# Fused cross-attention and switch feed-forward on one core: filler products on TensorE while it waits

## The chip, the core and the metric

The kernel runs on one core of a Trainium2 chip. The metric is the device time of one execution in microseconds. Before the change three executions took 325.19, 324.38 and 323.90 us (median 324.38). The engines are named PE (TensorE), DVE (VectorE), ACT (ScalarE), POOL (GpSimd) and SP (SyncE, which issues most of the DMAs).

## What is computed

Sixteen sequences of 128 tokens with 256 channels pass through a gated attention block (mLSTM form, 8 heads of 32) against a context, and then through a feed-forward layer in which each token goes to one of 8 experts.

```python
# attention: q = layernorm(x), k = v = ctx
ig = [q,k,v] @ igate_kernel + igate_bias ; fg = [q,k,v] @ fgate_kernel + fgate_bias
log_fg = log_sigmoid(fg); cs = cumsum(log_fg)
log_D = tril(cs_i - cs_j) + ig_j ; m = max_j(log_D); D = exp(log_D - m)
C = (q @ k.T / sqrt(32)) * D
h = C / (max(|sum C|, exp(-m)) + 1e-6) @ v
x = x + h * rsqrt(mean(h^2) + 1e-6)              # per head
# feed-forward: t = layernorm(x), one expert of 8 per token
p = softmax(t @ switch_w + switch_b); e = argmax(p)
x = x + p[e] * (gelu(t @ w1[e] + b1[e]) @ w2[e] + b2[e])
```

## The kernel before, in words

Every engine has a program of its own, written out by hand in order, and they meet at semaphores. Nothing reorders the work: what an engine waits for holds up all that stands behind it in its program.

**Opening.** For each of the 16 tiles of 128 tokens DVE and ACT compute the layer norm (`norm_pair`), PE transposes the normed tile and the context tile (`turn`, lines 825 and 828), ACT copies the columns out of the accumulation memory (line 687) and PE forms the gate inputs (`gate`, line 838). DVE's normalising step is line 1088.

**Gating stage.** DVE and ACT form the log forget gates; PE sums them cumulatively and transposes the input gates (lines 862 and 863), DVE scans for the running maximum, PE transposes the result (line 865). DVE splits the values in three parts of bf16, which go to memory and come back in another layout by DMA (lines 503 to 505, and 445 to 447). PE also forms two tiny sums (lines 867 and 874) for the scale of the expert weights.

**Attention.** Two tiles make a pair, and there are 8 pairs. For each tile PE adds mask and exponents (`scores`, lines 883 and 885, one product of 512 columns in bf16 each), ACT takes the exponential (line 723), PE forms the scores (line 893), DVE multiplies (line 1149), and PE forms the values (line 910). Beside it DVE and ACT convert the weights of the 8 experts into pairs of f16 (lines 699, 731 and 1230). After each pair come the norm of the heads, the residual (POOL, lines 566 and 573), and a second layer norm (DVE, line 1214); PE transposes the result (`turn_x1`, line 931), ACT copies it (line 738), and PE forms the router's inputs (`route`, line 919). The turns and routers of the last five pairs come after the attention loop, in a loop of their own.

**Between attention and feed-forward.** DVE turns the router's results into a one-hot table (line 1312). PE counts ranks (lines 964 and 965). DVE places every token (from line 1327 on), POOL multiplies out a table (line 620), and PE picks the tokens for each of 23 tiles (line 970). POOL then gathers rows by indirect DMA (line 627), DVE converts them, and PE turns them (`turn_tokens`, line 982).

**Feed-forward.** 23 tiles of 128 tokens, each with the weights of its expert: `up` (line 995, 48 products of 128 columns for a tile), gelu on ACT (line 803), DVE's split in two f16 halves (lines 1401 and 1404), `down` (line 1014, a product of 512 columns and one of 256 for each of 8 chunks), two tiles behind `up`. Results are added to the output by indirect DMA.

The accumulation memory has 8 banks of 512 columns. Bank 0 holds columns in the opening, exponents in attention, ranks after it, and expert results in feed-forward. Bank 3 holds gate inputs, the weight sum and the scores of the second half, and in feed-forward expert results. Tile `junk` takes the unread output of ACT's squares.

Of the kernel before, what the change touches and what calls it, by code (L numbers as in the profile page):

```python
# [30 lines left out]
P = 128  # L31
# [10 lines left out]
def xattn_ffn_kernel(nc, x, ctx_in, ig_w, ig_b, fg_w, fg_b, sw_w, sw_b, w1, b1, w2, b2, out):  # L42
    B, S, D = x.shape
    E, _, F = w1.shape
    N = B * S
    KC = D // P
# [6 lines left out]
    PAIRS = B // 2  # L53
# [16 lines left out]
    with ExitStack() as stack:  # L70
        def sb(name, shape, dt=F32):
            return stack.enter_context(nc.sbuf_tensor(name, shape, dt))

        def sem(name):
            return stack.enter_context(nc.semaphore(name))

        psum = stack.enter_context(nc.psum_tensor("psum", [P, 8, 512], F32))
# [7 lines left out]
        identb = sb("identb", [P, P], BF16)  # L85
# [3 lines left out]
        mask = sb("mask", [P, G, P], BF16)  # L89
# [50 lines left out]
        junk = r([HALF], F16)  # L140
# [86 lines left out]
        pool_step = sem("pool_step")  # L227
        ident_ready = sem("ident_ready")
        b1_ready = sem("b1_ready")
        heads_scaled = sem("heads_scaled")  # L230
        normed_ready = sem("normed_ready")
        presets_ready = sem("presets_ready")
# [29 lines left out]
        decay_ready = sem("decay_ready")  # L262
# [79 lines left out]
        def windows(v, first, step):  # L342

            return bass.AP(tensor=v.tensor, offset=v.offset + first, ap=[v.ap[0], [step, 3], [1, HD]])
# [468 lines left out]

        @block.tensor
        def _(pe):
            pe.wait_ge(ident_ready, 1)

            def turn(i, q):
# [39 lines left out]

            pe.wait_ge(presets_ready, 1)
            pe.wait_ge(head_rows_ready, 1)  # L860
            pe.wait_ge(log_forget_ready, 1)
            nc.tensor.matmul(cum_ps, log_forget, upto[:], start=True, stop=True)
            nc.tensor.transpose(igt_ps, gates[:, 0, :], ident[:]).then_inc(gates_turned, 1)
            pe.wait_ge(cum_max_ready, 1)
            nc.tensor.transpose(cmt_ps, cum_max, ident[:]).then_inc(cum_max_turned, 1)
            pe.wait_ge(b1_partial_ready, 1)
            nc.tensor.matmul(b1sum_ps, ones32[:], b1_partial[:], start=True, stop=True).then_inc(b1_summed, 1)
            pe.wait_ge(b1_sums_ready, 1)
# [2 lines left out]
            def sums(e):  # L871

                pe.wait_ge(sq_done, 2 * (e + 1))
                return nc.tensor.matmul(logit_ps[:, SUMS:SUMS + 2], ones32[:], partial_sums[:],  # L874
                                        start=True, stop=True)
# [21 lines left out]
            def values(i, q):  # L897

                b = 2 * i + q
                pe.wait_ge(product_ready, KC * (b + 1))
                pe.wait_ge(v_in[q], 16 * (i + 1))
                if not (isinstance(b, int) and b < 2):
                    pe.wait_ge(heads_scaled, i)
                for h in range(NH):
                    halfway = (D - HD * h) // 2
                    moving = windows(v_tile[:, q, :], HD * h, halfway)
                    target = windows(head_ps[q], HD * h, (ROW_SUM + 2 * h - HD * h) // 2)
                    last = nc.tensor.matmul(target, decay[:, q, P * h:P * (h + 1)], moving,  # L910
                                            start=True, stop=True)
                last.then_inc(heads_done, 1)

            def route(j):

                pe.wait_ge(ncols_ready, j + 1)
                for q in range(2):
                    for k in range(KC):
                        last = nc.tensor.matmul(  # L919
                            logit_ps[:, GW * q:GW * (q + 1)],  # L920
                            normed_cols[:, D * q + P * k:D * q + P * (k + 1)],
                            router_w[:, k, :], start=(k == 0), stop=(k == KC - 1))
                return last

            def turn_x1(j):
                pe.wait_ge(normed_ready, j + 1)
                if not (isinstance(j, int) and j == 0):
                    pe.wait_ge(ncols_ready, j)
                for q in range(2):
                    for k in range(KC):  # L930
                        last = nc.tensor.transpose(ncols_ps[:, D * q + P * k:D * q + P * (k + 1)],  # L931
                                                   normed_of(j)[:, q, P * k:P * (k + 1)], ident[:])
                last.then_inc(ncols_done, 1)

            def attention(i):
                scores(i, 0)
                if has(i, 1, PAIRS):
                    pe.wait_ge(logits_read, i)
                if has(i, 5, PAIRS):
                    route(i - 5)  # L940
                if has(i, 1, PAIRS):
                    sums(i).then_inc(logits_done, 1)
                if has(i, 4, PAIRS):
                    turn_x1(i - 4)
                if has(i, 1, PAIRS):
                    values(i - 1, 1)
                scores(i, 1)
                values(i, 0)

            sums(0).then_inc(logits_done, 1)  # L950
            for i in range(PAIRS):
                attention(i)


            values(PAIRS - 1, 1)
            for j in range(PAIRS - 5, PAIRS):
                pe.wait_ge(logits_read, j + 5)
                route(j).then_inc(logits_done, 1)
                if j + 1 < PAIRS:
                    turn_x1(j + 1)  # L960


            pe.wait_ge(onehot_ready, 1)
            nc.tensor.matmul(rank_ps, before[:], onehot_b, start=True, stop=True)
            nc.tensor.matmul(total_ps, onesb[:], onehot_b, start=True, stop=True).then_inc(ranks_done, 1)
            pe.wait_ge(spread_ready, 1)
            for h in range(2):
                pe.wait_ge(at_place_ready, h + 1)
                for b in range(B // 2 * h, B // 2 * (h + 1)):
                    last = nc.tensor.matmul(chosen_ps, at_place[:, b, :], spread[:, b, :, :].rearrange("p v s -> p (v s)"),  # L970
                                            start=(b == 0), stop=(b == B - 1))
            last.then_inc(chosen_done, 1)
            pe.wait_ge(route_ready, 1)
            pe.wait_ge(lo_ready, 2 * E)

# [72 lines left out]
        def _(dve):  # L1048
            steps = {}

            def link(sem_, ins):
# [2 lines left out]
                ins.then_inc(sem_, 1)  # L1054
                dve.wait_ge(sem_, steps[sem_.name])

            nc.vector.memset(router_w[:, :, E:], 0.0)
            nc.vector.memset(gate_w[:, :, 2 * NH:], 0.0)

# [414 lines left out]
```

## Time and profile before

| | us |
|---|---|
| median of three executions | 324.38 |
| the profiled execution | 324.51 |
| its span | 322.8 |
| PE busy | 267.5 |
| DVE busy | 244.5 |
| ACT busy | 181.4 |
| POOL busy | 136.6 |

The profiler records one execution. Its page cuts the span into 40 equal slices of 8.07 us and gives for each the busy tenths of every engine and the clock that TensorE was granted; the trace gives the same for any stretch and lists each instruction. In a row of the time-ordered view the first number is the start in us from the start of the span, the second how long it took; what stands in square brackets is how long the engine had been idle and what ended the wait. PEld is TensorE's loading of the stationary side, which overlaps with the products. Ends of products are modelled, since products are pipelined: the distance between two starts tells what one costs in a stream.

### The profile page before, as it was taken

The numbers are of one execution on the slowest core, as the hardware profiler recorded it, in microseconds if no ns is written. First come the engines' busy times: TensorE is split into PE (matmuls) and PEld (weight loads), VectorE is DVE, ScalarE is ACT, GpSimd is POOL, SyncE is SP. The second block draws the span as 40 slices with busy tenths as digits, with TensorE's granted clock in tenths as the row PEclk, the third lists the DMA queues.
The fourth block names the chain that finished last, engine by engine and source line by source line (L and its number), as shares of the span: only waits on it lengthen the run. The fifth ranks groups of instructions, "written<-read, shape, count | busy, mean of one in ns | idle before, by whom it ended". The sixth has DMA issues, their size and how long they took to land.

```text
span 322.8 us, 7946 instructions
## 1 busy us (share of the span) xinstructions
PE 267.5 (83%) x2277; PEld 197.7 (61%) x2277; DVE 244.5 (76%) x613; ACT 181.4 (56%) x353; POOL 136.6 (42%) x155
## 2 busy tenths in 40 slices
PE   2998399998979899777211999999999999999990
PEld 1997136654636475566201967777777777777760
DVE  3772556999999989966794478878788888878761
ACT  5555595999998977722100544554445545554430
POOL 7400016487456646044045323644535446233243
PEclk9999569999999899955555799999999999999997
DMA  6899496678541561102701512232222222212100
GB/s 151 279 339 338 139 325 201 199 228 292 212 142 44 186 197 41 49 32 92 233 2 49 198 35 33 40 60 35 40 43 35 44 44 33 43 19 27 18 9 0
DMA packets 30708, 36.50 MB, mean 113 GB/s; under 512 B 6017, under 2 KB 26689, under 8 KB 30545
## 3 DMA queue, kind: packets, MB, share of 16 engines
q1 hardware_dynamic: 23824, 29.80, 27.9%
q0 software_dynamic: 4416, 5.12, 9.5%
q10 hardware_dynamic: 2432, 1.11, 1.2%
q8 instruction: 22, 0.36, 0.5%
q14 instruction: 14, 0.11, 0.1%
HBM read 28.48 MB, written 8.45 MB: 114 GB/s over the span
## 4 chain that ended last, share of the span: by engine, by line
PE 59%; DVE 19%; issue 11%; DMA 4%; ACT 3%; DVEq 1%; POOLq 1%; POOL 0%; ACTq 0%; SPq 0%
PE psum L995 19%; PE psum L1014 18%; PE psum L838 5%; PE psum L893 4%; DVE shared L1149 4%; PE psum L919 2%; PE psum L910 2%; PE psum L982 2%; DVE shared L1354 2%; DVE shared L1214 1%; PE psum L825 1%; PE psum L828 1%; DVE stat L1198 1%; PE psum L931 1%; DMA rows<-in_x_dram 1%
## 5 line engine op out<-in xcount | busy, mean ns | idle before, releaser
L803 ACT ACTIVATE shared<-psum,b_cols,gelu_scale 128x128 f32<-128x128 f32 x184 | 69.2, 457 | 83.6 <-PE psum L995 83.6
L995 PE MATMUL psum<-shared,weights 128*128 128x128 f16 x1104 | 93.3, 222 | 1.6 <-DVE shared L1394 1.6
L995 PEld LDWEIGHTS psum<-shared,weights 128*128 x1104 | 78.6, 99 | 25.4 <-issue 3.4
L1014 PE MATMUL psum<-weights,shared 128*128 x368 | 87.6, 327 | 1.0 <-issue 0.3
L640 POOL DMA_INDIRECT out_dram<-shared,scatter_now x23 | 41.3, 1795 | 66.4 <-DVE shared L1424 66.4
L585 POOL COPY shared<-weights 32x256 f32<-32x256 f32 x48 | 24.6, 513 | 43.7 <-PE psum L893 40.2
L1230 DVE SCALAR_TENSOR_TENSOR weights<-weights,weight_scale 128x2048 f16<-128x2048 f32 (+1 forms) x16 | 37.5, 2345 | 2.8 <-ACT weights L731 2.4
L910 PEld LDWEIGHTS psum<-shared 128*128 128x128 f32 x256 | 30.1, 192 | 10.1 <-issue 7.6
L1404 DVE SCALAR_TENSOR_TENSOR shared<-shared,hidden_scale 128x512 f16<-128x512 f32 x46 | 34.5, 751 | 1.6
L910 PE MATMUL psum<-shared 128*128 128x96 f32 x256 | 31.5, 276 | 4.9 <-DVE shared L1149 2.4
L731 ACT ACTIVATE weights<-weights,weight_scale 128x2048 f16<-128x2048 f32 (+1 forms) x16 | 32.0, 1998 | 4.7 <-DVE weight_scale L1244 4.7
L699 ACT ACTIVATE shared<-weights 128x2048 f16<-128x2048 f32 (+1 forms) x16 | 30.5, 1906 | 1.5 <-PE psum L874 1.5
L1401 DVE TENSOR_SCALAR shared<-shared,hidden_scale 128x512 f16<-128x512 f32 x46 | 22.6, 491 | 11.4 <-ACT shared L803 11.4
L1014 PEld LDWEIGHTS psum<-weights,shared 128*128 128x128 f16 x368 | 26.7, 98 | 7.1 <-issue 1.8
L566 POOL TENSOR_TENSOR shared<-shared,head_rms 128x512 f32<-128x512 f32 x8 | 16.5, 2068 | 28.6 <-ACT head_rms L753 28.6
L893 PE MATMUL psum<-shared,weights 128*128 128x512 f32 x48 | 25.3, 652 | 2.0 <-DVE shared L1149 1.5
L627 POOL DMA_INDIRECT shared<-normed_dram,gather_now x19 | 19.9, 1048 | 14.2 <-DVE shared L1387 9.6
L1149 DVE SCALAR_TENSOR_TENSOR shared<-psum,shared 128x512 f32<-128x512 f32 x32 | 20.8, 681 | 4.6 <-PE psum L893 4.6
L1416 DVE SCALAR_TENSOR_TENSOR shared<-psum,y_scale,shared 128x256 f32<-128x256 f32 x23 | 11.1, 484 | 10.6 <-PE psum L1014 9.2
L723 ACT ACTIVATE shared<-psum 128x512 f32<-128x512 f32 x32 | 17.4, 588 | 2.7 <-PE psum L885 2.2
L838 PE MATMUL psum<-shared,weights 128*128 128x96 f32 x128 | 17.5, 284 | 0.0
L919 PEld LDWEIGHTS psum<-router_w,shared 128*128 128x128 f32 x64 | 12.7, 289 | 7.4 <-issue 7.4
(180 smaller groups left out, 357.3 us busy)
## 6 DMA issues: line engine op xcount, KB each, us to landing
weights<-in_L_ffn_w_dram SPq DMA_DIRECT2D x16, 1024.0 KB, 7.6
rows<-in_x_dram SPq DMA_DIRECT2D x8, 256.0 KB, 5.7
shared<-in_ctx_dram SPq DMA_DIRECT2D x8, 256.0 KB, 5.5
shared<-in_ctx_dram SPq DMA_DIRECT2D x16, 128.0 KB, 2.2
normed_dram<-shared SPq DMA_DIRECT2D x8, 256.0 KB, 2.1
out_dram<-rows SPq DMA_DIRECT2D x1, 2048.0 KB, 7.9
late_dram<-weights ACTq DMA_DIRECT2D x4, 256.0 KB, 6.1
shared<-late_dram SPq DMA_DIRECT2D x4, 256.0 KB, 6.5
```

Of the source, the lines that this page charges most:

```text
L640: pool.indirect_dma_start(out=out_f, out_offset=bass.IndirectOffsetOnAxis(ap=scatter_now[:, u:u + 1], axis=0), in_=y_tile[:, u % 2, :], in ...
L699: nc.scalar.activation(junk, raw(e)[:, HALF * j:HALF * (j + 1)], ACT.Square, accum_out=partial_sums[:, j:j + 1]).then_inc(sq_done, 1)
L731: nc.scalar.activation(part(e, W1HI + HALF * h, HALF), raw(e)[:, HALF * h:HALF * (h + 1)], ACT.Copy, scale=scale_of(e, h)).then_inc(hi_rea ...
L803: ins = nc.scalar.activation(hidden[:, q, P * c:P * (c + 1)], hidden_ps[q][c // 4][:, P * (c % 4):P * (c % 4 + 1)], ACT.Gelu_apprx_tanh, b ...
L838: last = nc.tensor.matmul(gates_ps[q][:, 0:GW], columns_of(t)[:, P * k:P * (k + 1)], gate_w[:, k, :], start=(k == 0), stop=(k == 2 * KC - 1))
L893: nc.tensor.matmul(score_ps[k], columns_at(b)[:, D + P * k:D + P * (k + 1)], q_diag[:, b % 2, G * P * k:G * P * (k + 1)], start=True, stop ...
L910: last = nc.tensor.matmul(target, decay[:, q, P * h:P * (h + 1)], moving, start=True, stop=True)
L995: last = nc.tensor.matmul(hidden_ps[q][c // 4][:, P * (c % 4):P * (c % 4 + 1)], part(e, w_at + F * k + P * c, P), tok_cols[:, q, P * (KC * ...
L1014: last = nc.tensor.matmul(out_, hid16[:, q, FC * P * j + P * c:FC * P * j + P * (c + 1)], w, start=(c == 0 and j == 0), stop=(c == FC - 1 ...
L1149: nc.vector.scalar_tensor_tensor(half, score_ps[k], HD ** -0.5, half, ALU.mult, ALU.mult).then_inc(product_ready, 1)
L1230: nc.vector.scalar_tensor_tensor(part(e, W1LO + HALF * h, HALF), raw(e)[:, HALF * h:HALF * (h + 1)], scale_of(e, h), part(e, W1HI + HALF * ...
L1404: nc.vector.scalar_tensor_tensor(hid16[:, q, FC * P + a:FC * P + b], hidden[:, q, a:b], hidden_scale[:, ds(e, 1)], hid16[:, q, a:b], ALU.m ...
```

## The change

A function on PE issues products whose results nobody reads. `keep_busy` issues n of them into a bank with given operands; `idle` uses the bf16 identity as the stationary side and the attention mask (512 columns of bf16) as the moving side. Every one writes a whole bank. Eleven come before anything else on PE, with the `junk` tile on both sides; for them DVE clears 512 columns of `junk` ahead of its other work, and PE waits for that on a new semaphore. In the gating stage 4, 5 and 9 stand ahead of three waits, and 9 more ahead of the attention loop, all into bank 0. After the attention loop 6 stand ahead of the last values, behind an added wait for all of ACT's exponentials, and 0, 4, 7, 4 and 4 ahead of the last five routers. Then 10 stand ahead of the wait for the one-hot table, 42 ahead of the wait for POOL's table and 22 ahead of the wait for the routing, into bank 3. In all 137 products are added; no other instruction is moved or taken away.

```diff
--- before.py
+++ after.py
@@ -227,6 +227,7 @@
         pool_step = sem("pool_step")
         ident_ready = sem("ident_ready")
         b1_ready = sem("b1_ready")
+        spare_ready = sem("spare_ready")
         heads_scaled = sem("heads_scaled")
         normed_ready = sem("normed_ready")
         presets_ready = sem("presets_ready")
@@ -813,6 +814,16 @@
 
         @block.tensor
         def _(pe):
+            def keep_busy(n, bank, stationary, moving):
+
+                for _ in range(n):
+                    nc.tensor.matmul(psum[:, bank, :], stationary, moving, start=True, stop=True)
+
+            def idle(n, bank):
+                keep_busy(n, bank, identb[:], mask[:].rearrange("p g s -> p (g s)"))
+
+            pe.wait_ge(spare_ready, 1)
+            keep_busy(11, 0, junk[:, 0:P], junk[:, 0:4 * P])
             pe.wait_ge(ident_ready, 1)
 
             def turn(i, q):
@@ -858,11 +869,14 @@
 
             pe.wait_ge(presets_ready, 1)
             pe.wait_ge(head_rows_ready, 1)
+            idle(4, 0)
             pe.wait_ge(log_forget_ready, 1)
             nc.tensor.matmul(cum_ps, log_forget, upto[:], start=True, stop=True)
             nc.tensor.transpose(igt_ps, gates[:, 0, :], ident[:]).then_inc(gates_turned, 1)
+            idle(5, 0)
             pe.wait_ge(cum_max_ready, 1)
             nc.tensor.transpose(cmt_ps, cum_max, ident[:]).then_inc(cum_max_turned, 1)
+            idle(9, 0)
             pe.wait_ge(b1_partial_ready, 1)
             nc.tensor.matmul(b1sum_ps, ones32[:], b1_partial[:], start=True, stop=True).then_inc(b1_summed, 1)
             pe.wait_ge(b1_sums_ready, 1)
@@ -948,21 +962,27 @@
                 values(i, 0)
 
             sums(0).then_inc(logits_done, 1)
+            idle(9, 0)
             for i in range(PAIRS):
                 attention(i)
 
 
+            pe.wait_ge(decay_ready, KC * B)
+            idle(6, 0)
             values(PAIRS - 1, 1)
-            for j in range(PAIRS - 5, PAIRS):
+            for j, n in zip(range(PAIRS - 5, PAIRS), (0, 4, 7, 4, 4)):
+                idle(n, 0)
                 pe.wait_ge(logits_read, j + 5)
                 route(j).then_inc(logits_done, 1)
                 if j + 1 < PAIRS:
                     turn_x1(j + 1)
 
 
+            idle(10, 3)
             pe.wait_ge(onehot_ready, 1)
             nc.tensor.matmul(rank_ps, before[:], onehot_b, start=True, stop=True)
             nc.tensor.matmul(total_ps, onesb[:], onehot_b, start=True, stop=True).then_inc(ranks_done, 1)
+            idle(42, 3)
             pe.wait_ge(spread_ready, 1)
             for h in range(2):
                 pe.wait_ge(at_place_ready, h + 1)
@@ -970,6 +990,7 @@
                     last = nc.tensor.matmul(chosen_ps, at_place[:, b, :], spread[:, b, :, :].rearrange("p v s -> p (v s)"),
                                             start=(b == 0), stop=(b == B - 1))
             last.then_inc(chosen_done, 1)
+            idle(22, 3)
             pe.wait_ge(route_ready, 1)
             pe.wait_ge(lo_ready, 2 * E)
 
@@ -1054,6 +1075,7 @@
                 ins.then_inc(sem_, 1)
                 dve.wait_ge(sem_, steps[sem_.name])
 
+            nc.vector.memset(junk[:, 0:4 * P], 0.0).then_inc(spare_ready, 1)
             nc.vector.memset(router_w[:, :, E:], 0.0)
             nc.vector.memset(gate_w[:, :, 2 * NH:], 0.0)
 
```

## Rows read from the trace of the kernel before

**Rows 1.** The page: its clock line (40 slices) and chain by engine.
```profile
PEclk9999569999999899955555799999999999999997
...
PE 59%; DVE 19%; issue 11%; DMA 4%; ACT 3%; DVEq 1%; POOLq 1%; POOL 0%; ACTq 0%; SPq 0%
```
**Rows 2.** By stretch: us, length, PE PEld DVE ACT POOL busy, PEclk, DMA share, GB/s.
```profile
31.00:32.00 1.00, 0.27 (x1) 0.30 (x2) 0.29 (x1) 1.00 (x2) 0.00 (x0) 0.80 1.08 401
137.00:138.00 1.00, 1.00 (x9) 1.00 (x8) 1.00 (x1) 0.19 (x1) 1.00 (x1) 0.71 0.00 0
181.00:182.00 1.00, 1.00 (x14) 1.00 (x13) 0.42 (x1) 0.91 (x3) 0.00 (x0) 0.60 0.38 135
183.00:184.00 1.00, 1.00 (x19) 0.93 (x16) 0.41 (x1) 1.00 (x4) 0.00 (x0) 1.00 0.97 410
```
**Rows 3.** In order of time, opening: start, us, engine, line, operation, idle before.
```profile
0.92 0.20 DVE L1057 MEMSET router_w<- 128x176 f32 x1 [0.78 <-PEq L1461]
...
8.20 1.99 PE L838 MATMUL psum<-shared,weights 128*128 128x96 f32 x8
...
9.44 0.83 DVE L1088 TENSOR_SCALAR shared<-rows,moments 128x256 f32<-128x256 f32 x2 [0.60 <-ACT moments L673]
...
12.29 1.03 PE L838 MATMUL psum<-shared,weights 128*128 128x96 f32 x8
```
**Rows 4.** In order of time, gating stage.
```profile
31.73 0.77 PE L862 MATMUL psum<-upto,shared 128*128 128x128 f32 x2 [1.49 <-DVE shared L1118]
...
37.80 0.59 PE L874 MATMUL psum<-partial_sums,ones 128*128 128x2 f32 x2 [0.26 <-DVE b_sums L1140]
...
39.89 0.61 PE L883 MATMUL psum<-mask,identb 128*128 128x512 bf16 x1 [1.50 <-DMA shared<-decay_dram]
```
**Rows 5.** The chain that ended last, first pairs of attention: start, us, what.
```profile
45.60 0.22 PE psum L883
...
48.69 1.76 PE psum L910 x16
...
58.79 1.27 issue
```
**Rows 6.** In order of time, products of 512 columns at full clock.
```profile
60.63 0.38 PE L885 MATMUL psum<-shared 15*128 15x512 bf16 x1
60.95 0.39 PE L883 MATMUL psum<-mask,identb 128*128 128x512 bf16 x1
...
187.37 0.50 PE L1014 MATMUL psum<-weights,shared 128*128 x2
...
187.71 0.50 PE L995 MATMUL psum<-shared,weights 128*128 128x128 f16 x6
```
**Rows 7.** In order of time, routers, turns and the last normalising.
```profile
124.87 1.03 PE L919 MATMUL psum<-router_w,shared 128*128 128x96 f32 x8
...
125.90 0.64 PE L931 MATMUL psum<-ident,shared 128*128 128x128 f32 x4
...
139.28 1.06 PE L931 MATMUL psum<-ident,shared 128*128 128x128 f32 x4
...
150.03 0.74 DVE L1214 TENSOR_SCALAR shared<-rows,moments 128x256 f32<-128x256 f32 x2 [0.98 <-ACT moments L673]
...
153.34 2.00 PE L919 MATMUL psum<-router_w,shared 128*128 128x96 f32 x8 [0.78 <-ACT shared L738]
```
**Rows 8.** In order of time, ranks read, tokens placed, first turn of tokens.
```profile
159.09 0.23 DVE L1327 COPY shared<-psum 128x128 f32<-128x128 f32 x1
...
168.47 0.82 PE L970 MATMUL psum<-shared 128*128 128x96 f16 x8 [10.32 <-POOL shared L620]
...
175.74 0.61 PE L982 MATMUL psum<-ident,shared 128*128 128x128 f16 x4 [5.37 <-DVE shared L1387]
```
**Rows 9.** In order of time, start of feed-forward.
```profile
177.48 3.38 PE L995 MATMUL psum<-shared,weights 128*128 128x128 f16 x30 [1.14 <-DVE shared L1394]
...
182.74 2.95 ACT L803 ACTIVATE shared<-psum,b_cols,gelu_scale 128x128 f32<-128x128 f32 x8 [0.83 <-PE psum L995]
```

## The prediction

> **What bounds the kernel now.** I read the page first: TensorE (PE) is busy 83% of the span, carries 59% of the chain of waits, and its clock line shows three stretches at half speed, one of them long [rows 1]. Then I read the granted clock microsecond by microsecond [rows 2]. It stands at 1.00 (2.4 GHz) or 0.50 (1.2 GHz) and nothing else, so a mixed microsecond dates the step. Row 31 has 0.80: the clock fell at 31.6. Row 137 has 0.71: it fell at 137.4. Row 181 has 0.60: it rose at 181.8. Ahead of each fall the engine had been waiting for others, ahead of the rise it had worked without a pause from 177.5. In the opening the profile writes 1.00, but durations tell otherwise: eight gate products take 1.99 us at 8.20 and 1.03 at 12.29 [rows 3], so the first five microseconds of work ran at half speed too.
>
> The kernel has four kinds of stretch. The opening (to 30 us) is bound by PE once it runs. The gating stage (30 to 40) is a chain of small DVE and ACT steps with PE round trips, at half clock. The first pairs of attention (40 to 59) are a solid PE chain, the first 5.7 us of it at half clock; from 58.79 the chain goes over to DVE [rows 5]. Between attention and feed-forward (137 to 177) PE's short jobs lie between long DVE and POOL work, all at half clock. Feed-forward (177 to the end) is PE without a gap.
>
> **Opening, 11 products.** DVE gets one memset (512 columns of f16) ahead of its others; the one it now begins with, at 0.92, takes 0.20 [rows 3], so PE can start near 1.3. DVE idles until its first input lands at 4.0, which hides it; without that cover it costs 0.3. Eleven products at a half-clock spacing of 0.43 (512 columns at 1.2 GHz) to 0.53 (the 0.32 found below, with its 512 columns at half the clock) end between 6.0 and 7.2, against a first real transpose at 6.33; the clock should rise among them and bring the end under 6.3. The real work then starts at full clock. The gate group at 8.20 would save 0.96, but its gain is lost: DVE's normalising of the next tiles begins only at 9.44, after ACT's rstd [rows 3], and the next turn needs it. Behind 9.44 one turn (four transposes, 0.42 less by [rows 7]) and the part of one gate group that still ran at half speed remain. Bounds 0 and 1.8; I take 0.55.
>
> **Gating stage, 4 + 5 + 9 products, and 9 before attention.** Price of one product of 512 columns at full clock: this very product, with the mask as moving side, is followed by the next after 0.32 (60.63 to 60.95), with 0.10 of weight load exposed behind a stationary side of other height (15 rows); in feed-forward 512 and 256 columns together take 0.34, or 0.227 per 512 [rows 6]. The fillers repeat one full-height stationary side, as feed-forward does, so I take 0.227, and keep 0.32 for the range. Then 4 take 0.91 in a wait of 1.49 (the one that ends at 31.73 [rows 4]), 5 and 9 lie in two waits of the same kind (1.1 and 2.0 us of filler), and the nine ahead of attention take 2.04 between the sums at 37.80 and the scores at 39.89, which wait for a DMA [rows 4]; that last gap becomes 2.2 long, because both sums in it shorten. So they fit, the last with 0.1 to spare. If the clock is held, the cumulative sum and the transpose behind it (0.77 for the first two passes [rows 4], 1.0 in all) halve: 0.5 off the path to the store of the decays and so off 39.89. The two tiny products at 37 and 37.8 (0.59 [rows 4]) shorten by 0.3 each, off ACT's path to the first weight split, which therefore does not become the bound. Bounds 0 and 0.7; I take 0.5.
>
> The Trainium skill has a rule that weighs between these two prices (page "TensorE: Matmul & The Clock Gate", section "Back-to-back issue gap"): products of 512 columns follow each other every N/2.4 + 2.5 ns, some 216 ns, and every N/1.2 at half clock. By it the 42 fillers below would take 9.1 us, by my price 9.5, by the attention row 13.3. The row of feed-forward agrees with the page, the attention row doesn't.
>
> **First pair of attention.** The chain of scores for the first tile runs from 39.89 to 45.60, 5.71 us at half clock; the same products for the second tile run from 45.60 to 48.69, 3.09 us at full clock [rows 4, 5]. That is 2.6 off. It survives: PE stays the chain until 58.79 [rows 5], and ACT, which also has the first splits and squares in this stretch, waits for PE twice within it. If ACT were the bound the gain would be 1.3. Bounds 1.3 and 2.7; I take 2.6.
>
> **Between attention and feed-forward.** Eight router products take 2.00 at half clock and 1.03 at full, four transposes 1.06 and 0.64 [rows 7]: 0.97 and 0.42 less. On the path lie, first, the router group of pair 3 and the turn of pair 4 (139.28), together 1.35 off, on which DVE waits. Then come the turn and router of pair 6 and of pair 7: 2.78 off if only PE counted. But the turn of pair 7 needs DVE's normalising, which runs 150.03 to 150.77 and moves up only by 0.38, with ACT's work ahead of it; so that turn starts 1.1 earlier, not 1.39, and 0.42 and 0.97 come behind it: 2.5. Sum 3.85. The last router group ends at 155.35 [rows 7], and DVE, which has ten small scale steps ahead of reading it, stood waiting for PE there. The fillers of 4 (0.91) lie in the waits for ACT's copy (0.6 and the latencies around it, about 0.9), 6 and 7 in longer ones. The 10 run while DVE makes the one-hot table (2.3 us of filler against 2.4); if late by less than 1 us they cost nothing, as DVE reads the ranks only at 159.09 [rows 8].
>
> **42 and 22 products.** 42 take 9.5 us in a wait of 10.32 that POOL's product ends; 22 take 5.0 in a wait of 5.37 for the gathered rows [rows 8]. Both fit, by 0.8 and 0.4; there the path is DVE, POOL and DMA, and PE's own small products hide beside them, so nothing is gained. At 0.32 each they would overrun by 3.1 and 1.7, at 0.43 (half clock) by 7.6 and 4.0.
>
> **Start of feed-forward.** Thirty products took 3.38 at half clock, 0.113 each [rows 9]; at full clock 19 start in a microsecond, 0.053 each [rows 2]. From 177.48 to 181.8 PE did in 4.3 us what takes 2.0: 2.3 off. ACT waits for PE there (0.83 at 182.74 [rows 9]) and feed-forward is PE-bound behind it, so all of it reaches the end. Bounds 1.0 and 2.6.
>
> **Sum.** 0.55 + 0.5 + 2.6 + 3.85 + 2.3 = 9.8. I give back 0.4 for fillers that end a little after what they wait for (some ten blocks, a few hundredths each). The profiled execution took 324.51 (span 322.8 and 1.7 around it): 324.51 - 9.4 = 315.1. It lies 0.1 above the median of 324.38, so the forecast stands at 315.1.
>
> **Rivals.** (a) The clock falls in the tail of attention in spite of the fillers. Between the router of pair 5 and the turn of pair 6 there are waits of some 1.3 us on either side with little between, much like what stood ahead of the fall at 137.4. Then the 2.5 us of pairs 6 and 7 are lost, and fillers at 0.43 delay the last two routers by some 0.8 each; the dense work soon brings the clock back. Time about 319. For it: the clock fell in the middle of attention too, in the fourteenth slice [rows 1], with PE busy for most of the slice. (b) The filler costs 0.32. Then the 42, the 22 and the 9 overrun by 3.1, 1.7 and 0.8, and the fours by 0.3 each: some 6.4 back, 321.5. (c) ACT or DVE bounds the first pairs: 1.3 less, 316.4. (d) The other side: the 42 meet a half clock and keep it, since products that nobody reads don't lift it. Then they run at 0.43: 7.6 + 4.0 over in the two long blocks alone, the nine ahead of attention 1.8 over, and no gain anywhere: 338. It decides as soon as one filler costs over 0.25 us, where the 42 outlast their wait. Against it: real products of the same size at 1.2 GHz brought the clock back by 45.60 [rows 5]. (e) The change doesn't do what it says, the clock falls and rises as before, and the fillers stay in the gaps: 324.5. The prices leave little room for that.
>
> **Chances.** Forecast 0.55, (a) 0.17, (b) 0.08, (c) 0.10, (d) 0.05, (e) 0.05. Range 312.5 to 321.5: below, the upper bounds of the terms; above, (a), (b) and (c). A measurement of this kernel tells some 0.5% (1.6 us) from no change. Faster by over 0.5%: 0.90, from the forecast and (a) to (c); within it: 0.05, case (e); slower: 0.05, case (d).
>
> **What would show it.** The clock line of the page should be full from the start to the end, save perhaps one fall in mid-attention. The gate group near 8 us takes about 1.0; scores begin near 38.9 and the second tile's near 42; the last router group ends near 148.4 on the new time axis; PE's wait ahead of the placing products shrinks from 10.3 to under 1 with POOL still named as what ends it; feed-forward's first 30 products take under 2 us. Fillers more than 0.25 us apart, a placing product that starts when the fillers end and not when POOL ends, or a clock at 0.50 in the 42 would make the prediction wrong.

## The result and the profile after

The changed kernel takes 321.1 us in the median of eight executions (318.67 to 323.45), the kernel before 324.81 on the same chip (323.60 to 325.59). The ratio is 0.9899, with a 95% interval from 0.9870 to 0.9927: 1.0% faster, some 3.3 us, where 9.4 were forecast. The direction was right, the size was not: about a third of the forecast's gain came. That the time still lies inside the range, just under its upper edge of 321.5, is luck: rival (b) set that edge with fillers at 0.32 us, and no filler cost that.

The profiled execution is the fastest of the eight: 318.67 us, span 316.9. So the profile flatters the change by some 2.4 us, and why it does is part of the answer. Where a later paragraph speaks of a usual execution, it is one of 321.74 us. This is the page of the changed kernel: PE's row and the clock line, in 40 slices of 7.92 us.

```profile
PE 286.8 (90%) x2414; PEld 200.4 (63%) x2414; DVE 244.6 (77%) x614; ACT 181.5 (57%) x353; POOL 139.0 (44%) x155
...
PEclk9999999999999999997999999999999999999996
```

Where [rows 1] had three stretches at half clock there is one notch left, in slice 19. The fillers do what they are made for in most places. Next, the same execution in order of time (start, us, engine, line; L820 is the filler, L897, L907 and L924 are lines 883, 893 and 910 of before, L849 is 838, L933 is 919, L990 is 970, L1016 is 995).

```profile
1.26 4.87 PE L820 MATMUL psum<-shared 128*128 128x512 f16 x11 [1.26 <-DVE shared L1078]
...
8.07 1.10 PE L849 MATMUL psum<-shared,weights 128*128 128x96 f32 x8 [0.34 <-ACT weights L688]
...
36.50 2.10 PE L820 MATMUL psum<-mask,identb 128*128 128x512 bf16 x9
...
38.53 0.39 PE L897 MATMUL psum<-mask,identb 128*128 128x512 bf16 x1
...
41.62 0.38 PE L897 MATMUL psum<-mask,identb 128*128 128x512 bf16 x1
...
48.49 0.39 PE L897 MATMUL psum<-mask,identb 128*128 128x512 bf16 x1 [1.86 <-DMA shared<-decay_dram]
...
141.93 1.10 PE L933 MATMUL psum<-router_w,shared 128*128 128x96 f32 x8 [1.83 <-ACT shared L739]
...
152.77 9.23 PE L820 MATMUL psum<-mask,identb 128*128 128x512 bf16 x42
...
163.35 0.52 PE L990 MATMUL psum<-shared 128*128 128x96 f16 x8 [1.36 <-POOL shared L621]
...
172.29 2.64 PE L1016 MATMUL psum<-shared,weights 128*128 128x128 f16 x30 [1.22 <-DVE shared L1416]
```

Read it from the top. The gate group at 8.07 takes 1.10 us against 1.99 [rows 3]. Scores of the first tile start at 38.53 against 39.89 [rows 4], those of the second at 41.62 against 45.44 (the chain of [rows 5] counts them from 45.60): 3.8 us ahead, close to the forecast's 3.6. And then comes a row that has no counterpart before: at 48.49, for the third tile, PE has stood idle for 1.86 us, and what ended it is the DMA that brings the exponents. The 42 fillers take 9.23 us and end ahead of POOL's table, which still ends the wait (1.36 us, for 10.32 in [rows 8]). Feed-forward's first 30 products take 2.64 us where [rows 9] had 3.38, and 1.6 was forecast.

SyncE's queue in the same execution shows what the exponents stood behind.

```profile
38.16 0.91 SPq L430 DMA_DIRECT2D weights<-in_L_ffn_w_dram  x2
39.12 1.09 SPq L457 DMA_DIRECT2D shared<-late_dram  x2
40.26 0.32 SPq L446 DMA_DIRECT2D shared<-negmax_dram  x1
40.62 0.31 SPq L448 DMA_DIRECT2D shared<-decay_dram  x1
```

Two transfers of 1 MB and two of 256 KB are issued ahead of two of 6 KB, and the small ones land 7.8 us after their issue: the last update of their semaphore comes at 48.45. In the trace of the kernel before, the same two are issued at 42.13 and 42.44, the last update comes at 50.35, and PE loads the stationary side of the third tile at 50.39:

```profile
50.39 0.10 PEld L883 LDWEIGHTS psum<-mask,identb 128*128 128x128 bf16 x1
```

So they had landed, with 0.04 us to spare. The change moves their issue and their landing up by 1.8 to 1.9 us, and PE by twice as much.

The one notch in the clock, by stretches of 4 us (the last three numbers are clock, DMA share, GB/s), lies behind the wait at 141.93 and before the turn of pair 6:

```profile
140.00:144.00 4.00, 1.20 (x9) 0.97 (x8) 3.23 (x8) 1.51 (x5) 2.38 (x3) 0.95 0.00 0
144.00:148.00 4.00, 3.82 (x19) 2.85 (x20) 1.98 (x9) 0.98 (x3) 1.49 (x6) 0.63 0.18 66
```

It fell at about 143.6 and was back at 147.0; PE was busy for 1.2 of the 4 us that end just behind the fall. That is rival (a), in its place, though at a smaller price.

### The profile page after: what moved, and what is told of

Same layout as the page of the kernel before. It is cut to its first block, busy times and chain, and to the rows that moved or that the text cites. A ratio compares the mean times of both kernels' runs of the same rounds, so it can differ in the third digit from the quotient of the medians.

```text
span 316.9 us, 8221 instructions
## 1 busy us (share of the span) xinstructions
PE 286.8 (90%) x2414; PEld 200.4 (63%) x2414; DVE 244.6 (77%) x614; ACT 181.5 (57%) x353; POOL 139.0 (44%) x155
## 4 chain that ended last, share of the span: by engine, by line
PE 57%; DVE 19%; issue 11%; DMA 5%; ACT 4%; SPq 1%; POOLq 1%; DVEq 0%; POOL 0%; ACTq 0%
PE psum L1016 21%; PE psum L1035 19%; PE psum L849 4%; DVE shared L1171 4%; DMA shared<-decay_dram 2%; PE psum L907 2%; PE psum L820 2%; PE psum L1003 2%; DVE shared L1376 2%; DVE shared L1236 1%; PE psum L933 1%; PE psum L836 1%; PE psum L924 1%; ACT weights L732 1%; ACT shared L700 1%
## 5 line engine op out<-in xcount | busy, mean ns | idle before, releaser
L1016 PE MATMUL psum<-shared,weights 128*128 128x128 f16 x1104 | 93.3, 220 | 1.4 <-DVE shared L1416 1.2
L1016 PEld LDWEIGHTS psum<-shared,weights 128*128 x1104 | 77.6, 98 | 26.0 <-issue 3.1
L924 PEld LDWEIGHTS psum<-shared 128*128 128x128 f32 x256 | 30.0, 192 | 9.5 <-issue 7.9
L924 PE MATMUL psum<-shared 128*128 128x96 f32 x256 | 31.5, 276 | 3.6 <-DVE shared L1199 2.4
L820 PE MATMUL psum<-mask,identb 128*128 128x512 bf16 x126 | 30.0, 387 | 0.0
L907 PE MATMUL psum<-shared,weights 128*128 128x512 f32 x48 | 23.7, 617 | 2.2 <-DVE shared L1171 1.5
L820 PEld LDWEIGHTS psum<-mask,identb 128*128 128x128 bf16 x126 | 12.5, 101 | 12.5 <-issue 0.6
```

Source lines behind the costliest of these rows:

```text
L820: nc.tensor.matmul(psum[:, bank, :], stationary, moving, start=True, stop=True)
L907: nc.tensor.matmul(score_ps[k], columns_at(b)[:, D + P * k:D + P * (k + 1)], q_diag[:, b % 2, G * P * k:G * P * (k + 1)], start=True, stop ...
L1016: last = nc.tensor.matmul(hidden_ps[q][c // 4][:, P * (c % 4):P * (c % 4 + 1)], part(e, w_at + F * k + P * c, P), tok_cols[:, q, P * (KC * ...
```

## The experiments

All times are medians against the kernel before in the same session on the same chip. The ratio to the kernel before is estimated from the single executions, so it can differ a little from that of the two medians; it has a 95% interval, in brackets, and the gains in us are taken from it. First the change was cut into four parts, each alone.

**Opening only.**
Against the kernel before (the definitions of `keep_busy` and `idle` left out, as in the next three):
```diff
+pe.wait_ge(spare_ready, 1)
+keep_busy(11, 0, junk[:, 0:P], junk[:, 0:4 * P])
...
+nc.vector.memset(junk[:, 0:4 * P], 0.0).then_inc(spare_ready, 1)
```


> Of the change only the 11 products ahead of the first turn (with DVE's memset); all other fillers are left out. Theory (each stretch gives what the profiles show in it): the opening ends 0.8 us earlier and nothing later takes it back, so 0.8 us below before. Rival 1 (the transfer of the exponents for the third tile bounds the first pairs): its issue moves with the opening, so still 0.8. Rival 2 (the opening's gain is taken back by a clock that falls elsewhere as often as before or more): within 0.4 of before. The trace should show the gate group near 8 us at 1.1 instead of 2.0 us.


Measured: 323.57 against 324.79, ratio 0.998 (0.9953 to 1.0007), some 0.7 us. In size that is the theory's 0.8, but the interval reaches to no change. The profiled execution (325.06, one of the slower ones) adds something that the sum had not counted: the clock, brought up early, fell again within the opening.

```profile
7.74 1.10 PE L849 MATMUL psum<-shared,weights 128*128 128x96 f32 x8 [0.34 <-ACT weights L688]
10.14 0.44 PE L836 MATMUL psum<-ident,shared 128*128 128x128 f32 x2 [1.29 <-DVE shared L1100]
...
12.88 1.72 PE L849 MATMUL psum<-shared,weights 128*128 128x96 f32 x8
14.44 0.38 PE L836 MATMUL psum<-ident,shared 128*128 128x128 f32 x2
14.66 0.38 PE L839 MATMUL psum<-ident,shared 128*128 128x128 f32 x2
14.88 1.03 PE L849 MATMUL psum<-shared,weights 128*128 128x96 f32 x8
```
A gate group takes 1.10, then, behind a wait of 1.29 for DVE, 1.72, then 1.03. The clock was down from 10.9 to 14.3, and the opening ended at 31.25, 1.3 us later than in the profile before. Early full clock does not stay by itself: in this execution it is as rival 2 says. The median sides with the theory, without deciding it.

**Gating stage and ahead of attention only.**
```diff
+idle(4, 0)
...
+idle(5, 0)
...
+idle(9, 0)
...
 sums(0).then_inc(logits_done, 1)
+idle(9, 0)
```


> Of the change only the 4, 5 and 9 products in the gating stage and the 9 ahead of attention. Theory (the exponents of the third tile land behind the weight transfer): scores of the first tile end 3.1 us earlier than before, but PE then stands 1.5 to 2 us ahead of the third tile for the exponents' DMA, and what is left is 1.1 to 1.6 us. Rival (the forecast's term): all 3.1 us reach the end. Rival 2: a clock fall moves in elsewhere and the total is within 0.5 of before.


Measured: 323.47, ratio 0.9975 (0.9949 to 1.0001), 0.8 us; the 3.1 us of the forecast are excluded, the theory's 1.1 to 1.6 and rival 2 are not. In its profile PE waits 2.60 us for the exponents' DMA, goes on with the third tile at 50.42, and the clock then falls at 52.0. The last tile's values start at 135.65, to the hundredth as in the profile of the kernel before. What the first tile gained is gone within two tiles.

**Router chain only.**
```diff
+pe.wait_ge(decay_ready, KC * B)
+idle(6, 0)
 values(PAIRS - 1, 1)
-for j in range(PAIRS - 5, PAIRS):
+for j, n in zip(range(PAIRS - 5, PAIRS), (0, 4, 7, 4, 4)):
+    idle(n, 0)
...
+idle(10, 3)
```


> Of the change only the 6 products ahead of the last values, the 0, 4, 7, 4 and 4 ahead of the routers and the 10 ahead of the one-hot wait. Theory (the clock still falls between the router of pair 5 and the turn of pair 6, where nothing fills the wait): 1.5 to 2.5 us below before. Rival (the forecast's term, clock held throughout): 3.85 below. Rival 2 (cold fillers hold the routers up): 0 to 1 below.


Measured: 322.39, ratio 0.9935 (0.9899 to 0.997), 2.1 us. The theory holds; its profile has the clock down from 145.3 to 152.1. The forecast's 3.85 is outside the interval.

**The 42 and 22 only.**
```diff
+idle(42, 3)
...
+idle(22, 3)
```


> Of the change only the 42 products ahead of the placing products and the 22 ahead of the first turn of tokens, entered at half clock. Theory (feed-forward's first products are bound by how fast TensorE's queue takes them, 0.088 us each, not by the array): 0.8 us gained there, and the 42, of which some 10 to 16 run at 0.427 before the clock rises, end 0.5 to 2 us after POOL's table: in sum 0.3 below to 1.2 above before. Rival (the forecast's 0.053 each): 2.3 gained, in sum 0.3 to 1.8 below before.


Measured: 324.57, ratio 1.0009 (0.9984 to 1.0035): nothing. That is inside the theory's range, in which a gain and a loss nearly cancel; of the rival's 0.3 to 1.8 below before, all beyond 0.5 is excluded. The block is entered at half clock, takes 11.3 us instead of 9.2, and the placing products start when it is over, not when POOL ends (164.25 + 3.82 = 168.07):

```profile
158.02 11.27 PE L819 MATMUL psum<-mask,identb 128*128 128x512 bf16 x41 [0.22 <-issue]
164.25 3.82 POOL L620 TENSOR_TENSOR shared<-shared 128x1536 f16<-128x1536 f16 x1 [15.46 <-DVE shared L1358]
169.13 0.84 PE L979 MATMUL psum<-shared 128*128 128x96 f16 x16
```
The four parts sum to 0.7 + 0.8 + 2.1 - 0.3 = 3.3 us, the change's own 3.3. Each part is known to some 0.8 to 1.1 us either way, so the sum agrees with parts that do not act on each other, and cannot exclude that they do by a microsecond or so.

**The changed kernel again.** No edit.


> The changed kernel once more, beside the next ones on the same chip. Theory (its executions differ by where the clock falls, since the waits left open each bring a fall in some executions and not in others): again 3 to 4 us below before, executions spread over 4 us or more, and the profiled one shows its falls behind the wait of the third tile (48 us) or between the routers of pairs 5 and 6 (142 us). Rival (the spread has nothing to do with the clock): times do not go with the mean granted clock of the executions.


Measured: 321.74 (320.19 to 323.88), ratio 0.9907 (0.9876 to 0.9939). Its profile (321.74) shows what a usual execution looks like. At the third tile:

```profile
49.31 0.39 PE L899 MATMUL psum<-shared 15*128 15x512 bf16 x1 [2.42 <-DMA shared<-decay_dram]
49.63 0.61 PE L897 MATMUL psum<-mask,identb 128*128 128x512 bf16 x1
50.17 0.60 PE L899 MATMUL psum<-shared 15*128 15x512 bf16 x1
50.70 3.78 PE L907 MATMUL psum<-shared,weights 128*128 128x512 f32 x4
```
The wait for the exponents' DMA is 2.42 us, and the clock falls 0.3 us behind it: the products before the fall take 0.39, those behind it 0.61, and the scores 3.78 where the profile above had 1.98. By the clock rows it was down from 49.6 to 56.4. The fastest execution went through a wait of 1.86 us there without a fall. From the second tile to the last one's values it is 3.2 us longer here, the router chain (which had no fall this time) is 0.9 shorter, and feed-forward, with a fall from 175.9 to 179.3, 0.5 longer: in sum 3.1 between the two spans. The mean clocks of the first eight executions order the same way at their ends: 0.985 for the fastest (318.67), 0.972 for the two slowest (323.02 and 323.45), 0.975 to 0.980 for the five at 321.

**Exponents ahead of the weights.** Same fillers.
```diff
-for j in range(2): weight_load(2, j)
-for q in range(2): late_load(LATE + q)
-for i in range(1, PAIRS + 4): attention(i)       # attention(1) began with exponent_loads(1, 0)
+weight_load(2, 0)
+exponent_loads(1, 0)
+weight_load(2, 1)
+for i in range(1, PAIRS + 4):
+    attention(i)
+    if i == 1:
+        for q in range(2): late_load(LATE + q)
```


> The changed kernel, with the exponents of the third tile issued behind the first half of the third expert's weights and ahead of its second half, and the two loads of late columns moved behind the next pair's issues. Theory (those exponents land behind 2.5 MB and hold TensorE up by 1.9 us at 48.5, and the wait lets the clock fall in some executions): the third tile starts near 46 and the time is 1.5 to 2.5 us below the changed kernel, so 5 to 6 below before. Rival 1 (ACT and DVE bound the first pairs as well): under 0.7 us better than the changed kernel. Rival 2 (the weights now land late): ACT waits for the third expert's second half near 53 and the time is as before or worse.


Measured: 318.0 (317.46 to 320.12), ratio 0.9796 (0.9761 to 0.9832), against 0.9907 for the changed kernel in the same session: intervals apart, and 3.6 us better. The theory's mechanism holds and its price of 1.5 to 2.5 was too low. From the second tile's scores to the last tile's values it is 89.4 us in this profile, 91.3 in the fastest execution of the changed kernel (the wait, and no fall) and 94.5 in the usual one (the wait and the fall): some 2 us for the wait and 3 for the fall. The edit moves the two late loads too, so it shows that what stood ahead in the queue held the exponents up, and not which transfer. PE goes through the third tile without a wait (the record of its first product is missing):

```profile
46.93 0.39 PE L902 MATMUL psum<-shared 15*128 15x512 bf16 x1
47.25 0.39 PE L900 MATMUL psum<-mask,identb 128*128 128x512 bf16 x1
```
The clock holds through attention to 141.5. Over all profiles: with the wait for the exponents open, the clock fell in it or within 2.2 us behind it in five of six (all but the fastest execution); in the three profiles with the wait closed it never did.

**The same order of DMAs in the kernel before.** The diff is that of the last, without fillers.


> The kernel before, with the same order of DMAs and no fillers. Theory (TensorE itself is the bound up to 58 us there, the exponents land in time for it): within 0.5 us of before. Rival (the transfer held the kernel before up too): 1 us or more below before.


Measured: 325.15 against 324.86, ratio 1.0003 (0.9979 to 1.0027). Nothing, as the theory says: a gain of 1 us, the rival's least, is excluded. PE was a bound in its own right before, and an earlier transfer alone gives nothing; behind the fillers it gives 3.6 us. This is the control that tells the two apart.

**Five more fillers ahead of the turn of pair 6.**
```diff
 if j + 1 < PAIRS:
+    if j == PAIRS - 3: idle(5, 0)
     turn_x1(j + 1)
```


> The changed kernel with 5 more fillers, between the router of pair 5 and the turn of pair 6, where TensorE waits 1.2 us for DVE. Theory (the clock falls there because two waits with 1 us of thin work between them stand close together): no fall between 136 and 160 us in the profile, router chain 1 us shorter, and 0.5 to 1.5 us below the changed kernel. Rival (the wait of 1.8 us behind the seven fillers alone brings the fall): the clock still falls at 142 to 146 and the time is that of the changed kernel within 0.3.


Measured: 321.51, ratio 0.989 (0.9851 to 0.993): not told apart from the changed kernel, but the interval holds the rival's nothing and the theory's 0.5 to 1.5 alike. Its profile has no fall between 136 and 160, as the theory says, but it has one at 49.4, at the third tile's wait and others at 124.5 and 168.9. As the changed kernel's second profile had no fall in the router chain either, one profile proves little here. All profiles together say more: with the router fillers in and this wait left open, the clock fell in the router chain in five of six; with the wait filled (here and in the last two versions below), in none of three.

**Expert number as a constant in the first two feed-forward tiles.** The two tiles take expert 0 whatever the routing.
```diff
-e_up = expert(s)
+e_up = expert(s) if s >= 2 else 0
```


> The changed kernel, with the expert number of the first two feed-forward tiles written as the constant 0 in the up products instead of read from a register; these tiles' results are then those of expert 0 whatever the routing. Theory (TensorE's sequencer bounds those products: an address computation of 46 ns stands ahead of every one or two of them, one in 0.124 us, where the clock is full): no address computation in those two tiles, a product in 0.055 to 0.065, up of tile 2 starts 1 to 2 us sooner after up of tile 0 than the 8.8 us of the changed kernel, and 0.8 to 1.6 us come off the time. Rival (the weights' loads at 96 ns or the array bound it): 0.088 per product stays, and the time stays within 0.3.


Measured: 320.65, ratio 0.9878 (0.9841 to 0.9915); by the time alone not apart from the changed kernel, but its profile is plain.

```profile
173.69 1.85 PE L1016 MATMUL psum<-shared,weights 128*128 128x128 f16 x30 [0.56 <-DVE shared L1416]
```
Thirty products take 1.85 us, and not 2.64. From the first product of tile 0 to the first of tile 2 it is 7.3 us, against 8.8 (9.3 before), and from there to the end nothing changes; the last 1.3 of the 7.3 are a wait for DVE, so DVE is the next bound. The theory's account of the trace holds: at full clock those products were bound by PE's sequencer. Its 0.8 to 1.6 us off the time is not confirmed by the interval. The trace of the changed kernel lists, in each of these two tiles, an address computation of 46 ns ahead of every one or two products, mostly one in 0.124 us, and 0.088 us per product (0.082 to 0.086 between starts); here they are gone. The changed kernel's row for this line (duration in ns min/median/max, first and last start):

```profile
L1016 PEldq FUSED_REGOPS  x736: 46/46/46, 172.2 to 302.6; - x184
```

**Without the 42 and the 22.**
```diff
-idle(42, 3)
-idle(22, 3)
```


> The changed kernel without the 42 and the 22 products, all other fillers kept. Theory (the wait of 10 us lets the clock fall, but PE's work there lies beside DVE, POOL and DMA, and feed-forward's start is bound by the sequencer): feed-forward starts at half clock and the time is 0.4 to 0.9 us above the changed kernel. Rival 1 (the forecast's term): 2.3 us above. Rival 2 (the two blocks cost as much as they give): equal within 0.2.


Measured: 322.13, ratio 0.991 (0.9874 to 0.9945), against 0.9899 and 0.9907 for the changed kernel. 64 of the 137 products have no effect that can be measured; the forecast's 2.3 is excluded, while the theory's 0.4 to 0.9 and rival 2 can't be told apart. The thirty products then take 3.38 again, at half clock, as in [rows 9].

**The two repairs together.** The exponents as above, and the five more fillers.


> The changed kernel with both the earlier exponents of the third tile and the 5 fillers between the router of pair 5 and the turn of pair 6. Theory (the two are independent, the second keeps the clock in the router chain in more executions): 0.3 to 1 us below the one with the exponents alone, so 6.5 to 7.5 below before. Rival (the 5 fillers do nothing): as the exponents alone, 6.6 below before.


Measured: 317.4 (316.61 to 317.71), ratio 0.9773 (0.974 to 0.9805): 7.4 us below before, and executions within 1.1 us of each other where the changed kernel's lie 4.8 apart. It beats both kernels. Against the exponents alone (0.9796, in another session) it is 0.7 us, which the intervals don't settle. Its clock line has one small notch, at the start of feed-forward:

```profile
PEclk9999999999999999999998999999999999999997
```

**More of the same.** The exponents ahead of both halves of the weights, 14 fillers for 7, and 3 in the opening.
```diff
-weight_load(2, 0)
 exponent_loads(1, 0)
+weight_load(2, 0)
 weight_load(2, 1)
...
-(0, 4, 7, 4, 4)
+(0, 4, 14, 4, 4)
...
 gate(i, 0)
+if i == 0: keep_busy(3, 7, junk[:, 0:P], junk[:, 0:4 * P])
```


> As the last, with the exponents of the third tile ahead of both halves of the third expert's weights, 14 instead of 7 fillers behind the turn of pair 5, and 3 more products behind the first gate group of the opening, into the bank that is free there. Theory (each closes a wait behind which some execution showed a fall, and the third tile starts another 0.5 us earlier): 7 to 8.5 us below before, and executions closer together. Rival (the weights of the third expert now land too late for ACT, near 50 us): 0.5 us or more above the last.


Measured: 317.63, ratio 0.9775 (0.9743 to 0.9807): the same as the last. A miss; no part of it is worth having. The third tile starts at 47.23, where it was 47.19 in the last version, so the half of the weights had not stood in its way. Two falls (60.0 and 121.5) came in attention, which has no fillers, and one at 172.7, at the start of feed-forward.

## Why the prediction was wrong, step by step

The starts of the same instructions cut each profiled execution into stretches (us): the opening to the transpose of the biases, the gating stage to the first tile's scores, the first tile to the second, the second tile to the values of the last, from there to the reading of the last logits, to the first product of feed-forward, and to the end. "Both repairs" is the version with the exponents ahead and five more fillers.

| | before | changed, fastest | changed, usual | both repairs |
|---|---|---|---|---|
| opening | 29.97 | 29.11 | 29.23 | 29.63 |
| gating stage | 9.92 | 9.42 | 9.55 | 9.62 |
| first tile | 5.55 | 3.09 | 3.10 | 3.10 |
| rest of attention | 90.21 | 91.29 | 94.46 | 89.56 |
| router chain | 19.73 | 17.37 | 16.47 | 16.47 |
| placing and gathering | 22.10 | 22.01 | 22.07 | 21.96 |
| feed-forward | 145.29 | 144.62 | 145.11 | 145.10 |

- **Opening, 0.55.** Nothing speaks against it: 0.3 to 0.9 in the profiles of the table, 0.7 for the part alone, whose interval reaches zero. That the clock could fall again within the opening was not foreseen.
- **Gating stage, 0.5.** Right: 0.3 to 0.5. All four blocks fitted their waits; the nine ahead of attention took 2.10 us and ended with the DMA.
- **Filler price, 0.227.** Right: 42 in 9.23, 0.22 each. The attention row's 0.32 was the wrong neighbour, and rival (b) falls. The Trainium skill's N/2.4 + 2.5 ns, some 216 ns (page "TensorE: Matmul & The Clock Gate", section "Back-to-back issue gap"), agrees with the trace: from start to start the 42 take 0.216 us each ((9.23 - 0.39)/41). The section gives that gap for a product by itself, and some 131 ns for a stream with weight loads; these 42, each with its weight load, are at the 216 and not at the 131, and the measurement decides.
- **First pair of attention, 2.6, "it survives".** The first half is right: 5.55 to 3.10. The second half is the step that failed. I read "PE stays the chain until 58.79" [rows 5] as leave for PE to move up by 3 us, and asked whether ACT could follow, but not whether the transfers could. The exponents landed 0.04 us before PE needed them, so of PE's advance only what their issue moved up could be kept. The rest of attention grew by 1.1 us in the fastest execution and 4.3 in the usual one: the wait of 1.9 to 2.4 us for the exponents, and in most profiles a clock fall behind this wait, which the change itself had made. (The 90.21 of the kernel before holds a fall too, from 110.1 to 113.5.) With the transfer out of the way the stretch is 89.56. From the third tile's start to the last one's values it is then 84.7 us; the four profiles of kernels that don't hold the clock in gating, and have no fall in mid-attention, have 84.1 to 84.3 there. So even then some 0.5 us are taken back; which of ACT's and DVE's waits take them was not tested. That is of the kind of rival (c), at less than half of its 1.3.
- **Router chain, 3.85.** The mechanism was right, and the size is 3.3 where the clock holds (16.47), 2.4 where it falls for a while. Rival (a) is real, but costs some 1 us and not 4: the clock is back after 3.4 us, and the routers of pairs 6 and 7 run at full clock. The part alone gave 2.1. Where the remaining 0.6 of the 3.85 went was not traced.
- **42 and 22, nothing.** Right: they fit, and gain nothing by themselves. Entered cold, they overrun by 1.1 us.
- **Start of feed-forward, 2.3.** Mis-sized: 0.2 to 0.7 in the profiles. I took 0.053 us per product from the microsecond behind the rise of the clock [rows 2]. In that microsecond the array was working off a backlog that the sequencer had built while the array ran at half clock; the row shows the array's speed and not the stream's. The trace of the kernel before has it, by the products and address computations of line 995 up to 182 us and up to 184 us:

```profile
L995 PE MATMUL psum<-shared,weights x41: 219/314/314, 177.5 to 182.0; 128*128 128x128 f16 x41
L995 PEldq FUSED_REGOPS  x34: 46/46/46, 177.4 to 181.9; - x34
...
L995 PE MATMUL psum<-shared,weights x74: 219/246/314, 177.5 to 184.0; 128*128 128x128 f16 x74
L995 PEldq FUSED_REGOPS  x50: 46/46/46, 177.4 to 183.9; - x50
```

  A tile has 32 computations for 48 products. So 34 are good for 51 products where 41 had started, and 50 for 75 where 74 had: the sequencer was ten products ahead, and 2 us later one. At full clock from the start, the sequencer is the slower one at 0.088. With the computations gone the two tiles take 2.0 us less than before, near the forecast's 2.3. And in four profiles, the usual one among them, the clock falls within 1 us of the start of feed-forward; why it does there was not tested.
- **Chances.** The forecast had 0.55. By the time alone rival (b), with 0.08, is the nearest to what came, and its cause is not this one; by the cause (c) is, with 0.10. The missing rival was a transfer, and its landing 0.04 us ahead of its reader stood in the same trace.

In sum: of the 6.1 us that were expected and did not come, the feed-forward term holds 1.6 to 2.1, the router chain 0.5 to 1.5, and the rest, 2.5 to 4, is put down to the third tile's wait with its clock fall. The repair of that one step gave 3.6 us.

## What to carry to other kernels

When a busy engine is to start something earlier, ask of the transfers what one asks of the engines: when was this buffer's DMA issued, what stands ahead of it in the queue, and when did it land? A small transfer behind large ones is hidden until its reader gets faster, and a repair that gave nothing before can then be worth as much as the change itself. And where a gain hangs on the clock, a wait that is left open brings a fall in one execution and none in the next: profile more than one execution before reading a difference, and price a stream from a stretch in which it has run in steady state, not from the moment after a change of speed.

## What the runs showed of the hardware

The clock fell from 2.4 to 1.2 GHz behind waits of one to three us. PE had been waiting 1.3 us for DVE shortly before the fall at 10.9 in the opening-only profile, 1.8 and then 1.2 us around the fall at 143.6, and 2.4 us before the one at 49.6. The waits at these last two places passed without a fall in the other of the changed kernel's two profiles. A product whose stationary side lies at an address computed from a register costs PE's sequencer 46 ns for the computation, and a stream with mostly one such computation in 0.124 us gives 0.082 to 0.088 us per product of 128 columns, against 0.056 to 0.061 with fixed addresses. Products that nobody reads kept the clock at 2.4 GHz: the 42 ran at 0.22 us each for 9.2 us, where it had been at 1.2 GHz before. Two transfers of 6 KB issued behind 2.5 MB in the same queue landed 7.8 us after their issue.
